# Attention loops with a ring of two batches of gathered rows in place of four

### What does this kernel compute?

```python
h = (x @ W).reshape(n, heads, ch)
es = (h * a_src).sum(-1)
ed = (h * a_dst).sum(-1)
e = leaky_relu(es[src] + ed[dst], 0.2)
m = segment_max(e, dst)
w = exp(e - m[dst])
alpha = w / segment_sum(w, dst)[dst]
out = segment_sum(h[src] * alpha[:, :, None], dst)
```

### Which lines change?

The ring has 32 slots in place of 64, and `batches`, which each engine's program is laid out by, takes two batches a pass. The waits on two counters that count one for every second batch are written by `RB // 2`, which was 2 and is 1.

```diff
-RB = 4
+RB = 2
...
-   dve.wait_ge(s_dlow[h], 16 * (j // 2 + 1) if isinstance(j, int) else 16 * (m[0] * 2 + m[1] // 2 + 1))
+   dve.wait_ge(s_dlow[h], 16 * (j // 2 + 1) if isinstance(j, int) else 16 * (m[0] * (RB // 2) + m[1] // 2 + 1))
...
-   dve.wait_ge(s_cut[h], 16 * C * ((j // 2 if isinstance(j, int) else m[0] * 2 + m[1] // 2) + 1))
+   dve.wait_ge(s_cut[h], 16 * C * ((j // 2 if isinstance(j, int) else m[0] * (RB // 2) + m[1] // 2) + 1))
```

### What does the profiler show before the change?

One profiled execution on the slowest core, in us unless ns is written; L12 is line 12 of the kernel. 1 busy time (PEld: TensorE's weight loads), 2 busy tenths in 40 slices (PEclk: granted clock), 3 DMA queues, 4 the chain that ended last, 5 costly groups with the idle time before them and its releaser, 6 DMA issues. The chain is left out here.

```text
span 4198.8 us, 79054 instructions
## 1 busy us (share of the span) xinstructions
PE 2847.1 (68%) x11878; PEld 1667.5 (40%) x11879; DVE 2934.4 (70%) x9405; ACT 2069.1 (49%) x7236; POOL 2424.9 (58%) x2516
## 2 busy tenths in 40 slices
PE   3667777777772566776777761856677777777775
PEld 1444444444441344454445430445222222222254
DVE  3477777777778676677767676556777777777745
ACT  0277887888871333333333330300566666666622
POOL 0277777777740377777777742000677777777700
PEclk8777776877776777667766675955799999999987
DMA  1544444444431344444444432277333333333321
GB/s 33 173 128 138 132 132 133 132 134 136 132 84 42 110 130 130 130 130 135 128 130 130 129 110 77 90 274 274 88 105 105 105 105 105 105 105 105 105 76 61
DMA packets 226596, 504.62 MB, mean 120 GB/s; under 512 B 63303, under 2 KB 118677, under 8 KB 226405
## 3 DMA queue, kind: packets, MB, share of 16 engines
q0 software_dynamic: 119808, 329.87, 28.6%
q1 hardware_dynamic: 99541, 166.43, 11.9%
q10 hardware_dynamic: 7056, 6.53, 0.5%
HBM read 469.46 MB, written 33.16 MB: 120 GB/s over the span
## 5 line engine op out<-in xcount | busy, mean ns | idle before, releaser
L971 POOL DMA_INDIRECT ring<-h_rows,idx x1664 | 1600.4, 962 | 842.7 <-issue 377.1
L1217 PE MATMUL sum<-ring,hot 128*128 128x264 f32 (+1 forms) x3328 | 1375.2, 554 | 32.9 <-issue 10.9
L1022 ACT ACTIVATE ring<-ring 128x64 f32<-128x64 f32 (+1 forms) x4160 | 1163.3, 364 | 0.1
L1621 POOL DMA_INDIRECT rows<-x_rows,idx x832 | 789.1, 948 | 645.9 <-SPq L1610 385.6
L1065 DVE TENSOR_TENSOR acc<-acc,sum 128x264 f32 (+1 forms) x1664 | 704.0, 423 | 442.2 <-PE sum L1217 418.3
L1733 PE MATMUL sum<-rows,hot 128*128 128x458 f32 x1664 | 791.3, 610 | 272.8 <-DVE hot L1690 265.7
L1217 PEld LDWEIGHTS sum<-ring,hot 128*128 128x128 f32 x3328 | 797.2, 266 | 241.9 <-issue 58.7
L1043 DVE TENSOR_SCALAR hot<-iota_row,dst_step 128x128 f32<-128x128 f32 x1664 | 509.2, 306 | 119.9 <-PE sum L1217 76.5
L1733 PEld LDWEIGHTS sum<-rows,hot 128*128 128x128 f32 x1664 | 273.7, 197 | 789.8 <-DVE hot L1690 504.5
L1699 DVE TENSOR_TENSOR acc<-acc,sum 128x458 f32 x832 | 523.6, 629 | 45.7 <-DVE acc L1699 22.0
L1637 ACT ACTIVATE distance<-iota_row,et_step 128x200 f32<-128x200 f32 x832 | 374.0, 450 | 26.5 <-issue 19.7
(11 more groups left out here) (271 smaller groups left out, 3085.5 us busy)
## 6 DMA issues: line engine op xcount, KB each, us to landing
dlow<-dst_local_by_step SPq DMA_DIRECT2D x156, 512.0 KB
ring<-h_rows,idx POOLq DMA_INDIRECT x1664
dlow<-relation_by_step SPq DMA_DIRECT2D x52, 512.0 KB
rows<-x_rows,idx POOLq DMA_INDIRECT x832, 2.8
h_rows<-hout ACTq DMA_DIRECT2D x49, 130.0 KB, 3.1
h_rows<-hout SPq DMA_DIRECT2D x49, 128.5 KB, 2.2
x_rows<-xin SPq DMA_DIRECT2D x49, 128.5 KB, 2.3
x_and_loop_rows<-x_all SPq DMA_DIRECT2D x7, 896.0 KB
```

Source lines behind the costliest of these rows:

```text
L971: pool.indirect_dma_start(out=ring[:, r * U + u, 0:D + C], out_offset=None, in_=rows_d, in_offset=bass.IndirectOffsetOnAxis(ap=idx[:, r * ...
L1022: last = nc.scalar.activation(ring[:, slot, o], ring[:, slot, o], ACT.Copy, scale=ring[:, slot, D + c:D + c + 1])
L1217: nc.tensor.matmul(ps[u % 4][:, 0:W], hot[:, u, :], ring[:, r * U + u, :], start=True, stop=True).then_inc(s_mm, 1)
L1621: pool.indirect_dma_start(out=rows[:, u, 0:D + 1], out_offset=None, in_=k.x1_d, in_offset=bass.IndirectOffsetOnAxis(ap=idx[:, u:u + 1], ax ...
```

### How long did it take before?

| | us |
|---|---|
| median of 3 runs | 4205.35 (4197.16 to 4206.72) |
| the profiled execution | 4200.56 |
| its span | 4198.8 |
| VectorE busy | 2934.4 (70%) |
| TensorE busy | 2847.1 (68%) |
| GpSimd busy | 2424.9 (58%) |
| ScalarE busy | 2069.1 (49%) |
| gathers of the attention loops, busy | 1600.4 (1664 of them) |
| their first and last start | 172.7 and 2474.4 |

### What was expected?

A cycle through TensorE's order, holding gather 1 until the previous batch lands, was to set the pace: 2.0, 18.45 and 2.3 us, say 22.9 us; 2.7 us more for about 100 batches, 270 us, giving 4475 us, range 4410 to 4560.

### What happened to the run time?

The edit cost 9.9% of the run time.

With the ring of two the kernel took 4618.1 us (4617.64 to 4618.77, four runs), against 4204.36 us before, measured beside it: a ratio of 1.0987, with a 95% interval of 1.0968 to 1.1006. It is 413.7 us slower.

What follows compares the result with a forecast made beforehand.

Steps and rivals of the forecast that it cites:

- a cycle of copy, matmul, fifteen gathers and a landing: Attention loops: gather 1 can't be issued until the previous batch has landed completely; 2.7 us for each of about 100 batches.
- the sum of the cycle: Attention loops, one batch from score copy to score copy: 22.75 us, say 22.9, against 20.2 before.
- Score copy to gather 1: Attention loops, from a batch's score copy to the next batch's gather 1: 1.8 us plus 0.2 us, 2.0 us.
- The first part, up to the sum of matmul 1: Attention loops, TensorE: from the score copy to the end of matmul 1 takes 1.8 us.
- waking GpSimd: Attention loops, GpSimd starting the held gather 1 after matmul 1 ends: estimated 0.2 us.
- Gathers 1 to 15: Attention loops, GpSimd issuing fifteen gathers: fourteen steps of 1.25 us and one of 0.95, 18.45 us.
- matmul 9: Attention loops, TensorE: where it comes late, a batch takes a little more, 22.9 us instead of 22.75.
- The landing: Attention loops, from the last gather of a batch to its score copy: 2.3 us, from turns of 2.4 and 1.9.
- gather 0 costs nothing: Attention loops: its slot is free early, as matmul 0 ends 2.1 us before the score copy.
- passes of two batches change little: Code around the attention loops: back edges double, code gets shorter; both effects small, and GpSimd waits there anyway.
- Its way to a loss of nothing: GpSimd's gathers 0.95 us apart after release, winning back 4.2 us a batch: 4200 us; faster 0.03, within 0.3% 0.04.

### Why the direction was right and the size too small

The prediction said that a gather would have to wait for the slot that matmul 1 of two batches earlier reads, that TensorE puts the next batch's transposed scores ahead of that matmul, and that the loops become a cycle of copy, matmul, fifteen gathers and a landing. This is shown. The main cause of the 413.7 us is that wait: with the wait alone put into the old kernel, with its ring of four and its passes of four, the time was 4625.93 us; the changed kernel took 4618.1. With the transposition moved two matmuls back and the ring left at two, the time fell to 4428.82 us; the same move without the wait changed nothing (4203.61 us against 4205.39).

The step that failed is the sum of the cycle, and in it above all the term from the score copy to gather 1. The sum was put at 22.9 us and is 24.3; for 102 turns that is 1.4 us each, the 143 us by which 4475 us fell short. By its terms:

- Score copy to gather 1: put at 2.0 us, measured 3.16 and 3.05. In a usual turn it is 2.85 and 2.74 us. The first part, up to the sum of matmul 1, was put at 1.8 us, from the matmul's modelled end. But VectorE starts to add that sum 2.18 us after the copy (605.46 to 607.64 in one turn of the changed kernel). The trace of the kernel before shows the same 2.18 us, behind the copy at 579.12, and the prediction passed over it:

```profile
581.30 0.43 DVE L1065 TENSOR_TENSOR acc<-acc,sum 128x264 f32 x1 [2.05 <-PE sum L1217]
```

The second part, waking GpSimd, was put at 0.2 us; no row shows that term, since before the change no gather in the loops stood idle for longer than its usual 0.30 us. In the changed kernel GpSimd starts 0.67 us after VectorE does. These two make 0.85 us of the miss. The rest is a delay in seven batches of each layer, told below.

- Gathers 1 to 15: put at 18.45 us, measured 19.16 and 19.23. Before the change the same stretch took 18.62 and 18.70 us, because single gathers are longer than 0.95 us (up to 1.44): the median, 946 ns, was taken where a sum needs the mean, 962 ns. The rest is mostly gather 9. The prediction named matmul 9 and gave it 0.15 us; the start of gather 9 comes 1.6 and 1.75 us after that of gather 8, not 1.25, as matmul 9 stands behind the transposed maxima. Moving those maxima by two matmuls, on top of the transposition's move, was worth 71 to 78 us.
- The landing: put at 2.3 us, measured 2.02 in both layers, so 0.3 us too long. The forecast took it from two turns of before, 2.4 and 1.9 us; over all turns of before it averages 2.52 and 2.44. Some of those landings ran beside another load, and ahead of 14 copies of the first layer ScalarE wasn't idle at all, so that they tell of ScalarE and not of a landing.

The prediction also said that gather 0 costs nothing, as its slot is free before the copy. This held: in one turn of the changed kernel it goes out at 603.53, ahead of the copy at 605.46. It said that passes of two batches change little. This held as well: the old kernel with the wait alone, whose passes are of four, is as slow to within 8 us. Its way to a loss of nothing, gathers 0.95 us apart after a hold, didn't come: they follow at 1.25 us (608.31, 609.56, 610.81 in one turn).

TensorE's order is why two batches cost so much: with two of its transpositions put two matmuls later each, the ring of two lost 153 us (4351.01 against 4198.33) and not 414. What is left is the rest of the same cycle, with turns of 22.22 and 21.27 us. In one turn of the changed kernel ScalarE has scaled the rows that stand ahead of the score copy in its program, those of steps 0 to 2, by 600.12 us. Matmul 1 needs only the row of step 1, yet TensorE is idle for 5.79 us, up to 605.92, for the one transposition that stands ahead of it. The Trainium skill says in "PSUM — Partial Sum Buffer", section "Engine vs sequencer instructions", that matmuls start and complete in program order. The trace agrees: matmul 1 begins at 606.25, 0.33 us after the start of the transposition at 605.92 that it had to stand behind.

### What carries over to other kernels?

When a ring is cut, don't ask only whether its producer or its consumer is busy: follow one slot round, through each engine's program order, and add up the turn. If a turn holds "everything has landed", "then one consumer step", "then all of the next batch is issued", the producer's pace is no longer the period but one term of it. A hold is also cheap to loosen, by a few slots (in the old kernel, gathers let out four steps ahead of a ring of two brought the time to within 0.4%) or by the place of one instruction in the consumer's program (189 us here, with the ring left at two); and when one hold is eased, look for the next in the same cycle before counting the gain. A constant that no row shows, such as an engine's wake-up, deserves a wide bound when it is paid once in every turn, and an end that the profile models is better read from the start of the engine that waits for it.

### What was not expected of the hardware?

The landing of a batch, from the end of its last gather's instruction to the score copy, goes with what else was just issued. In the first layer of the kernel before, the four landings whose last gather ended within 0.3 us after the issue of the 512 KB load of `dlow` took 3.7 to 3.9 us, three at 0.8 to 0.9 us after it 3.1 to 3.2. In the changed kernel all last gathers end 2.8 us or more after it, and nearly all their landings take 1.8 to 2.3. So the cycle moved the gathers out of that load's way. In the old kernel with a wait two matmuls short of that of a ring of two they fell back into it, with 3.28 and 2.85 us on average. That the load is the cause is argued from this order in time; no run moved the load alone. The Trainium skill, in "DMA: Bandwidth & Descriptors", section "Anatomy of one DMA — SWDGE (gpsimd) path", gives such a transfer a fixed cost of about 2.0 us, most of it behind the last byte. The landing of 2.0 us away from the load, though counted from the end of the gather's instruction, is close to that.

Only some of these kernels show a further delay ahead of a gather. In the changed kernel, around 336 us:

```profile
334.19 0.95 POOL L971 DMA_INDIRECT ring<-h_rows,idx  x1 [0.30 <-issue]
335.83 0.32 ACT L996 ACTIVATE es_of_batch<-ring 128x64 f32<-128x64 f32 x1 [4.76 <-DMA ring<-h_rows,idx]
...
338.05 0.43 DVE L1065 TENSOR_TENSOR acc<-acc,sum 128x264 f32 x1 [5.36 <-PE sum L1217]
...
341.45 0.96 POOL L971 DMA_INDIRECT ring<-h_rows,idx  x1 [6.30 <-PE sum L1217]
```

VectorE has the sum of matmul 1 at 338.05, and GpSimd starts only at 341.45, 5.62 us after the copy, where 2.85 is usual. This comes ahead of gather 1 at every seventh batch, seven times in each layer, and makes 14 x 2.7 = 38 us of the loss. In the old kernel with the wait alone, whose passes are of four, it comes at every fifth batch and is 2.0 us. In the kernel before no gather shows it. With the wait two matmuls short no gather shows it in this rhythm; one near the end of each layer stands idle for 2.6 to 2.7 us. With TensorE's transposition moved and the ring left at two it is there, although gather 1 is not held, so it isn't the hold itself. Nor is it a load of instructions: in the changed kernel the profile shows no packet of that kind from 280 to 1425 us or from 1735 to 2875 us, where all fourteen delays lie. Its cause stays open, and no run here was made for it.
